# Cross-attention of a decoder layer: two alternating pairs of score banks, contexts by couples of key tiles, the row maximum over couples of keys, and the rotation in pieces

## What was changed

- Scores alternate between banks 0, 1 and 2, 3; a tile's product is of the difference to the tile two before it, and the maximum is added to the first two tiles. The tiles go in six couples and one single: scores of two tiles, then contexts of two tiles.
- The maximum goes over 836 couples of keys instead of 1608 columns: one product of the first key, one of the gap between the two keys (`kgap`). ScalarE writes the gap's positive part to SBUF, and one VectorE operation adds it to the first product and takes the maximum. A group has 8 such rounds of 418 columns, in one pair of banks (6, 7), 11 rounds ahead of the group in which they run.
- The rotation of a batch is cut in six pieces, put behind GpSimd's adds of two groups; the combined sum moves from GpSimd to VectorE.
- Query projections, sums, key transposes and the transposed maximum share bank 5; queries have three buffers; the projection comes before the group's fifth couple. Some small tables move, or are loaded later.

```diff
-CW = 402
-NCHUNK = QT * 2
+HEAD = 6
+CW = 418
+NW = 2 * CW
+ROUNDS = QT
+AHEAD = 11
+GROUPS = 7
+SLOTS = 8
...
-        late = """... KD.2 M.15 MX.0 W.1 KD.3 W.2
-                  MT.0 MR.0 QP.1 W.3"""
+        late = """... KD.2 M.15 W.1 QP.1 KD.3
+                  MT.0 MR.0 M.16 W.2 M.17 W.3 M.18 M.19 M.20 M.21"""
...
             def scores(g, kt):
+                bank = 2 * (n % 2)
-                if n:
-                    pe.wait_ge(s_exp, n)
+                if n >= 2:
+                    pe.wait_ge(s_exp, n - 1)
...
-                        last = mm(ps[0:m, half, :], w[rows, b % 2, at], q[rows, g % 2, :],
-                                  start=kt == 0 and w is dhi and q is qhi, stop=kt > 0 and q is qlo, skip_group_check=True)
-                if kt == 0:
+                        last = mm(ps[0:m, bank + half, :], w[rows, b % 2, at], q[rows, g % 3, :],
+                                  start=kt < 2 and w is dhi and q is qhi, stop=kt >= 2 and q is qlo, skip_group_check=True)
+                if kt < 2:
...
+            def max_chunk(r, keys):
+                g, i = divmod(r, ROUNDS)
+                b, (t, part) = g // UNITS, divmod(i, 2)
+                if keys is kgap:
...
+                    if r:
+                        pe.wait_ge(s_mrd, r)
+                else:
+                    pe.wait_ge(s_above, r + 1)
...
+                    last = mm(ps[:, 6 + half, 0:CW], qhi[rows, g % 3, t * P:(t + 1) * P], keys[rows, b % 2, at],
+                              start=True, stop=True)
...
             for g in range(G):
-                for kt in range(KT):
-                    scores(g, kt)
...
+                for k in range(GROUPS):
+                    if k == 4:
+                        r = round_in(g, 4)
+                        if g + 2 < G:
+                            project_queries(g + 2, 0)
+                        if r is not None:
+                            max_chunk(r, kgap)
+                        if g + 2 < G:
+                            project_queries(g + 2, 1)
+                        if r is not None:
+                            max_chunk(r, khi)
+                    r = round_in(g, slot_of(k))
+                    for kt in tiles_of(k):
+                        scores(g, kt)
+                    if r is not None:
+                        max_chunk(r, kgap)
+                    if k == 0:
+                        if g:
+                            context(KT * g - 2)
+                            context(KT * g - 1)
+                    elif k < HEAD:
+                        context(KT * g + 2 * k - 2)
+                        context(KT * g + 2 * k - 1)
+                    else:
+                        context(KT * g + KT - 3)
+                    if k == 1 and g:
                         add_up(g - 1)
...
+                    if r is not None:
+                        max_chunk(r, khi)
+                    if key_job(g, k) is not None:
+                        prepare_keys(g // UNITS + 1, key_job(g, k))
+                    if k == 5 and g + 1 < G:
                         transpose_max(g + 1)
...
+            def above_zero(r):
+                act.wait_ge(s_mch, 2 * r + 1)
+                if r:
+                    act.wait_ge(s_mrd, r)
+                acts(above[:, :, :], ps[:, 6:8, 0:CW], ACT.Relu).then_inc(s_above, 1)
...
-            def rotate(b):
...
+            def rotate(b, piece):
...
             for g in range(G):
-                if g:
-                    combine(g - 1)
-                for kt in range(1, KT, 2):
-                    add_odd(g, kt)
-                    if kt == 5 and g:
+                for k in range(1, HEAD):
+                    add_odd(g, 2 * k + 1)
+                    if k == 3 and g:
                         norm(g - 1)
-                if g % UNITS == 0 and g // UNITS + 1 < B:
-                    rotate(g // UNITS + 1)
+                    if g // UNITS + 1 < B:
+                        if g % UNITS == 0:
+                            rotate(g // UNITS + 1, k - 1)
+                        elif g % UNITS == 1 and k == 1:
+                            rotate(g // UNITS + 1, 5)
...
+            def larger_of_pairs(r):
+                g, i = divmod(r, ROUNDS)
+                t, part = divmod(i, 2)
+                dve.wait_ge(s_mch, 2 * r + 2)
...
+                for half in range(2):
+                    q = half * (QT // 2) + t
+                    before = mxs[:, g % 2, 0, q:q + 1] if part else -3.0e38
+                    ins = V.tensor_tensor_reduce(out=above[:, half, :], in0=ps[:, 6 + half, 0:CW], in1=above[:, half, :], scale=1.0,
+                                                 scalar=before, op0=ALU.add, op1=ALU.max,
+                                                 accum_out=mxs[:, g % 2, part, q:q + 1])
+                ins.then_inc(s_mrd, 1)
...
             for g in range(G):
...
+                    if k == 2 and g:
                         reciprocal_sum(g - 1)
...
+                    if k:
+                        add_even(g, 2 * k)
+                    elif g:
+                        combine(g - 1)
+                    if r is not None:
+                        larger_of_pairs(r)
...
+                    if k == 5 and g + 1 < G:
                         max_rows(g + 1)
```

More of the change, by code:

```diff
@@ L104, in build @@
         est = big[:, 15872:16384]
-        corr = big[:, 16384:16896]
+        above = part(16896, 16896 + NW, a=2)
+        bvo_sb = part(18432, 18944, a=2)
+        corr = big[:, 24064:24576]
+        rank = part(24576, 24576 + TT * E, a=TT)
+        ones64 = big[:, 24704:24768]
+        gate_sb = big[:, 24768:24768 + KD * E]
         kraw = sb("kraw", [P, KT, DC])
@@ L138, in build @@
         rt = big[:, 17000:17000 + 6 * TT * E].rearrange("p (a t e) -> p a t e", a=6, t=TT)
-        rs = sb("rs", [P, 6, TT])
+        rs = part(24800, 24800 + 6 * TT, a=6)
         cmb = part(18000, 18000 + TT * E, a=TT)
@@ L180, in build @@
         for i, j in enumerate(bank_jobs):
-            bank_of[j] = i % 8 if j in early else i % 3
+            bank_of[j] = i % 8 if j in early else i % 5
             filled[j], before[j] = i + 1, user.get(bank_of[j])
@@ L266, in build, with tiles_of, round_in, slot_of @@
         PAIRS = NE // 2 - 1
[L267 to L276, removed]
+        PIECES = ((0, 1, 2, 3), (4, 5, 12), (6, 7, 8, 9), (10, 11))
+        KEYS_AT = {(1, 0): 0, (1, 4): 1, (1, 6): 2, (2, 0): 3, (2, 4): 4, (2, 6): 5, (3, 0): 6, (3, 4): 7}
+        def tiles_of(k):
+            return (2 * k, 2 * k + 1) if k < HEAD else (KT - 1,)
+        def round_in(g, slot):
+            r = SLOTS * g + slot + AHEAD
+            return r if r < ROUNDS * G else None
+        def slot_of(k):
+            return k if k < 4 else k + 1
+        def key_job(g, k):
+            return KEYS_AT.get((g % UNITS, k)) if g // UNITS + 1 < B else None
         def kgroup(i):
@@ L289, in keys_read, with misc_free @@
                 eng.wait_ge(s_klo, 4 * (b - 1) + i - 3)
-            elif i >= 0:
-                eng.wait_ge(s_khi, 4 + 8 * (b - 1) + i + 1)
+            elif i >= 2:
+                eng.wait_ge(s_kgap, 2 * (b - 1) + i - 1)
+            else:
+                eng.wait_ge(s_khi, 4 + 6 * (b - 1) + i + 1)
+        misc = [("QP", 0), ("QP", 1), ("MT", 0)]
+        for g in range(G):
+            for k in range(GROUPS):
+                if k == 1 and g:
+                    misc.append(("SUM", g - 1))
+                if k == 4 and g + 2 < G:
+                    misc.append(("QP", g + 2))
+                if key_job(g, k) is not None:
+                    misc.append(("KP", 8 * (g // UNITS + 1) + key_job(g, k)))
+                if k == 5 and g + 1 < G:
+                    misc.append(("MT", g + 1))
+        misc.append(("SUM", G - 1))
+        def misc_free(eng, user):
+            n = misc.index(user)
+            if n == 0:
+                return
+            kind, u = misc[n - 1]
+            if kind == "QP":
+                eng.wait_ge(s_qlo, u + 1)
+            elif kind == "MT":
+                eng.wait_ge(s_mrow, u + 1)
+            elif kind == "SUM":
+                eng.wait_ge(s_rec, u + 1)
+            else:
+                keys_read(eng, u // 8, u % 8)
         block = es.enter_context(nc.Block())
@@ L339, in _ @@
                         sp.dma_start(mneg[row:row + 1, :].rearrange("o (t q) -> o t q", t=QT // 2).bitcast(f32),
-                                     mrow[4 * half:4 * half + 4, n % 2, part, :].bitcast(f32)).then_inc(s_mq, 16)
+                                     mrow[4 * half:4 * half + 4, part, :].bitcast(f32)).then_inc(s_mq, 16)
             sp.wait_ge(s_pv, KT * G)
@@ L369, in fresh_bank, with key_transposes @@
                     evacuated(pe, before[j])
-            def key_transposes(out_bank, keys, i):
-                for n, kt in enumerate(kgroup(i)):
+            def key_transposes(out_bank, keys, tiles):
+                for n, kt in enumerate(tiles):
```

(174 more changed lines are left out.)

217 lines of the change are left out of this document (93 added, 124 removed).

## The computation

```python
# b=4, s=256, DIM_Q=256, H=16, K=128, D_C=64, R=64, l=1601
q_hk = (hidden_q @ Wq.T).reshape(b, s, H, K)
q_big = jnp.einsum('bshk,hkq->bshq', q_hk, w_kc_q)
sin, cos = _rope_tables(l, D_C, kv_c.dtype)
kv_rope = kv_c * cos[None] + _rotate_half(kv_c) * sin[None]
q_r = jnp.einsum('bshq,hqr->bhsr', q_big, W_qr)
k_r = jnp.einsum('bld,hdr->bhlr', kv_rope, W_kr)
scores = jnp.einsum('bhsr,bhlr->bhsl', q_r, k_r)
attn = jax.nn.softmax(scores, axis=-1)
ctx_c = jnp.einsum('bhsl,bld->bhsd', attn, kv_rope)
ctx_lat = jnp.einsum('bhsd,hkd->bshk', ctx_c, w_kc_kv)
out = ctx_lat.reshape(b, s, H * K) @ Wo.T
```

## Where the time went without the edit

| | |
|---|---|
| median of 3 runs | 973.73 us (971.3 to 974.46) |
| profiled execution, its own time | 973.28 us |
| its span, 12,862 instructions | 971.4 us |
| PE (TensorE matmul) busy | 893.7 us, 92% |
| DVE (VectorE) busy | 588.2 us, 61% |
| ACT (ScalarE) busy | 394.0 us, 41% |
| POOL (GpSimd) busy | 349.6 us, 36% |
| mean granted TensorE clock | 0.985 of full speed |

### Profiler output for the unedited kernel

How to read it: one execution, slowest core, us unless ns; L and a number is a source line. 1 busy time by engine, 2 the same in 40 slices (tenths; PEclk the granted TensorE clock), 3 DMA queues, 4 the chain that set the end, 5 groups by cost and what they waited for, 6 DMA issues and landing times.

```text
span 971.4 us, 12862 instructions
## 1 busy us (share of the span) xinstructions
PE 893.7 (92%) x4784; PEld 510.2 (53%) x4784; DVE 588.2 (61%) x784; ACT 394.0 (41%) x526; POOL 349.6 (36%) x169
## 2 busy tenths in 40 slices
PE   6899896999996999996999999999999999999998
PEld 3576542434433434432444434333587777777776
DVE  3547674686783876784776876784345444444444
ACT  3234443444443454442444444445325333333332
POOL 0400066544447543547443543544311121212120
PEclk9999997999997999998999999999999999999999
DMA  9120000000000000000000000000110111111111
GB/s 307 66 88 1 19 1 1 1 1 1 19 1 1 1 1 1 19 1 1 0 1 2 1 2 1 0 2 0 38 38 22 56 39 55 43 52 56 38 38 44
DMA packets 8879, 25.70 MB, mean 26 GB/s; under 512 B 1440, under 2 KB 1952, under 8 KB 8736
## 3 DMA queue, kind: packets, MB, share of 16 engines
q1 hardware_dynamic: 8832, 25.06, 7.8%
HBM read 23.87 MB, written 1.05 MB: 26 GB/s over the span
## 4 chain that ended last, share of the span: by engine, by line
PE 71%; DVE 10%; POOL 6%; ACT 5%; issue 5%; DMA 1%; SPq 1%; ACTq 0%; DVEq 0%; POOLq 0%
PE ps L393 14%; PE ps L652 13%; PE ps L413 12%; PE ps L676 8%; DVE mxp L1105 4%; PE ps L449 4%; ACT big L781 3%; PE ps L620 3%; DVE big L1133 2%; PE ps L429 2%; PE ps L664 2%; PE ps L540 2%; PE ps L462 2%; POOL big L1015 1%; PE ps L374 1%
## 5 line engine op out<-in xcount | busy, mean ns | idle before, releaser
L781 ACT ACTIVATE big<-ps 128x1024 f32<-128x1024 f32 (+1 forms) x208 | 212.8, 1023 | 279.3 <-PE ps L393 251.3
L1105 DVE TENSOR_REDUCE mxp<-ps 128x2 f32<-128x804 f32 x256 | 246.3, 990 | 112.2 <-PE ps L449 111.3
L413 PE MATMUL ps<-big,kvn 128*64 128x512 f32 (+1 forms) x832 | 226.3, 622 | 0.2 <-ACT big L781 0.2
L1015 POOL TENSOR_TENSOR big<-big 128x1024 f32<-128x1024 f32 x64 | 156.9, 2452 | 156.1 <-ACT big L781 156.1
L393 PE MATMUL ps<-arr 64*128 64x512 f32 (+1 forms) x1248 | 202.4, 429 | 7.4 <-ACT big L781 6.1
L393 PEld LDWEIGHTS ps<-arr 64*128 64x128 f32 (+1 forms) x1248 | 100.3, 183 | 168.1 <-ACT big L781 112.6
L652 PE MATMUL ps<-arr 128*128 128x512 f32 x600 | 146.1, 392 | 0.3 <-issue 0.2
L1133 DVE TENSOR_TENSOR big<-big 128x1024 f32<-128x1024 f32 (+1 forms) x80 | 108.8, 1360 | 32.5 <-ACT big L781 32.5
L652 PEld LDWEIGHTS ps<-arr 128*128 128x128 f32 x600 | 109.6, 189 | 21.4 <-issue 0.4
L1043 POOL TENSOR_TENSOR arr<-big,arr 128x768 fp32r<-128x768 f32 x25 | 45.8, 1832 | 203.3 <-ACT arr L888 203.3
L449 PE MATMUL ps<-arr 64*128 64x402 f32 x512 | 86.1, 370 | 26.8 <-DVE mxp L1105 26.5
(11 more groups left out here) (139 smaller groups left out, 741.1 us busy)
## 6 DMA issues: line engine op xcount, KB each, us to landing
big<-in_ffw SPq DMA_DIRECT2D x25, 448.0 KB, 3.2
big<-in_wq SPq DMA_DIRECT2D x4, 512.0 KB, 14.0
big<-in_wo SPq DMA_DIRECT2D x4, 512.0 KB, 6.0
kraw<-in_ctxk SPq DMA_DIRECT2D x4, 416.0 KB, 3.3
big<-in_wkcq SPq DMA_DIRECT2D x4, 384.0 KB, 13.2
x_sb<-in_x SPq DMA_DIRECT2D x2, 512.0 KB, 6.5
arr<-mrow SPq DMA_DIRECT2D x64, 2.0 KB
out<-x_sb SPq DMA_DIRECT2D x4, 256.0 KB, 2.1
```

The costliest lines, as they stand in the source:

```text
L413: last = mm(ps[64 * r:64 * r + 64, 2, :], kvn[0:m, (g // UNITS) % 2, kt, 0, :], probs[0:m, n % 4, r * 512:r * 512 + 512], start=kt == 0, s ...
L781: acts(probs[0:m, n % 4, :].rearrange("p (h q) -> p h q", h=2), ps[0:m, 0:2, :], ACT.Exp).then_inc(s_exp, 1)
L1015: nc.gpsimd.tensor_tensor(accP, accP, probs[:, n % 4, :], ALU.add).then_inc(s_addP, 1)
L1105: V.reduce_max(mxp[:, part, :, t], ps[:, bank:bank + 2, 0:CW], AX.X).then_inc(s_mrd, 1)
```

## Measured

New time over old: 1.0443, so slower.

The changed kernel takes 1016.5 us (median of 4 runs, 1012.77 to 1017.24) against 972.51 us of the kernel before (median of 4 runs): a ratio of 1.0443, interval 1.0409 to 1.0476. It is 4.4% slower, where 916 us and "faster" were predicted. The profiled execution took 1012.77 us, its span 1011.0 us.

A forecast was written before the change was run, and what follows sets the result against it. The prediction took TensorE to bound the cross-attention, with waits on top. Savings of 31 + 34 + 20 less 27 us added gave 58 us off, so 916 us, range 888 to 952, with 93% for faster.

The forecast's parts named there:

- TensorE bounds the cross-attention: Cross-attention stretch: TensorE bounds the time, and what else shows is time in which it is kept waiting.
- The maximum: 20 us off: TensorE's 21 us of waits for VectorE reductions: a round costs VectorE 1.2 us instead of 1.98, 20 us off.
- The other side: Fused operation at 1186 ns for 512: rounds of 4.6 us, bank pair paces groups, about 985 us; slower given 5%.
- The rotation: GpSimd's rotation in pieces, combining on VectorE: three TensorE waits of 7.45 us and slow matmuls go, 31 us off.
- Scores and contexts by couples: TensorE in cross-attention: a couple of tiles saves switches into scores and contexts, 0.35 us, 96 times, 34 us off.
- 15 us for the maximum's rows: Maximum's rows reach scores with one key tile and no query projection between: 1 us added for each of 15 groups.
- 6 us for a longer start: Start ahead of the groups: a round passes ScalarE and has only one pair of banks, 6 us added.
- 6 us for second additions and wider chunks: TensorE's path: a second addition of the maximum and wider chunks, 6 us added.

## Looking back

### Why the prediction was wrong

The main cause of the slower kernel is the order of two pieces of work on VectorE. In the third couple of every group but the first, VectorE takes the reciprocal of the last group's sums, and an addition, before it reduces a round of the maximum that lies ready. It waits for ScalarE's estimate of that reciprocal, which ScalarE does only after the couple's second exponential. Meanwhile the maximum's only pair of banks is full, and TensorE, whose next matmuls stand behind a product for these banks, stops for 3.55 us in the group looked at (4.4 us at most), then runs slow: eight context matmuls took 3.68 us instead of 1.94 us, at a granted clock of 0.50 instead of 1.00. With the reciprocal put behind the round, and nothing else moved, the changed kernel took 943.3 us instead of 1016.5 us, 3.3% faster than the kernel before instead of 4.4% slower. The two profiled executions are 67 us apart. TensorE's waits for the maximum gave 47 us of it (57.7 to 10.8 us), and matmuls at the full clock most of the rest: TensorE's busy time fell by 19.6 us with the same matmuls, and the groups two to nine, seven of which had run at a mean granted clock of 0.92 to 0.96, all ran at 1.00.

The kernel before had the same order (reciprocal ahead of the reductions of its tile), and lost little by it. In a group looked at, VectorE waited 1.11 us for the estimate, and TensorE 0.73 us behind it:

```profile
420.75 0.69 DVE L1140 TENSOR_TENSOR big<-big,ps 128x512 f32<-128x512 f32 x1 [1.11 <-ACT big L809]
...
423.60 0.45 PE L449 MATMUL ps<-arr 64*128 64x402 f32 x2 [0.73 <-DVE mxp L1105]
```

Its chunks went to two pairs of banks in turn, and the estimate stood behind one exponential instead of two with a positive part between them. That this is why it lost little follows from the traces and was not tried.

Point by point:

- *TensorE bounds the cross-attention, and what else shows is waiting.* Right, before and after: TensorE was busy for 92% and 90% of the span.
- *The maximum: 20 us off, because a round costs VectorE 1.2 us instead of 1.98.* This is the step that failed. The durations were right (0.59 and 0.65 us for an operation, 0.08 us for the accumulator read behind it, which overlaps the next operation, so that a round took 1.1 to 1.2 us; 864 ns for ScalarE's part). What was read wrong is what the wait consists of: it was taken to shrink with VectorE's busy time, but it hangs on what stands ahead of a reduction in VectorE's order (shown by the move of the reciprocal) and on how many chunks TensorE can put down meanwhile (read from the code, not tried). Both could be seen beforehand: in the profile, 13.2 us in which VectorE waited for the estimate, and in the change, the one pair of banks. In place of 20 us off, the waits grew by 32 us and took the clock with them, for which nothing had been set down. With the reciprocal moved they came to 10.8 us, 15 us less than before: most of the forecast saving was there.
- *The other side: the fused operation might run like the scalar-tensor one, 1186 ns for 512 columns, and the pair of banks would pace every group at 985 us.* The condition did not hold, and the slower end came by another way, through the same pair of banks. The slow operation reads both inputs from SBUF (1103 ns for 512 columns after the change, 2.15 ns a column), the fused one reads one of them from PSUM (591 ns for 418, 1.41 ns a column). The Trainium skill, "Vector Engine (DVE) Microarchitecture Reference", section "Points that are easy to get wrong", says that the scalar-tensor-tensor operation halves its throughput with two SBUF sources that are not bf16. The trace agrees with that as far as it goes: a plain addition that also reads both inputs from SBUF took 1.21 us for 1024 columns, 1.18 ns a column. That the place of the inputs, and not the operation, makes the fused one faster was not tried.
- *The rotation, one long piece of GpSimd's work for which TensorE waits 7.45 us three times: 31 us with the slow matmuls behind it.* These waits did go. With the reciprocal moved, the three long groups of the changed kernel take 34.5 us instead of 44.7, 31 us together, and are level with the other groups; the other parts of the change act in these groups too, and no run took the rotation's part out of the changed kernel. What the pieces are worth depends on the rest: in the kernel before, the pieces alone gained 7 us, and with the combined sum on VectorE 10 us, as TensorE's waits for the maximum rose from 25.9 to 38.4 us (39.1 with the moved sum). In a stretch looked at, one of VectorE's additions ran beside an add and a piece of GpSimd and took 2.74 us, and the reductions behind it came late (before, 2.08 us at most; in the mean 1.49 us instead of 1.36). That explains a part only: groups without a piece grew as well, and the cause of that stays open. The Trainium skill, "SBUF — State Buffer", section "Who interferes with whom", says that a VectorE operation with two SBUF inputs contends with a GpSimd operation that reads SBUF; the longer additions agree.
- *Scores and contexts by couples, for fewer switches of TensorE between the two: 0.35 us a couple, 34 us.* No run had the couples alone. By the traces the direction is right, the size too large. In one group of the kernel with the reciprocal moved, five couples took 25.4 us, less 5.0 us for the sums, the projection with its extra round and a wait: 4.09 us each, with two chunks. In one group of the kernel before, tiles with one chunk and no wait took 2.16 us each, 4.32 us for two. That is an estimate of 0.23 us a couple, 22 us for 96. The second chunk of a round now stands between contexts and scores and bears a switch itself (0.39 us in the chain of the changed kernel, where the first takes 0.19 us).
- *On the path: 15 us for the maximum's rows, 6 us for a longer start, 6 us for second additions and wider chunks.* The DMA waits came to 13.9 us (1.3 us before). The start was mis-sized: 10.2 us in the changed kernel, where 11 rounds go one after the other through ScalarE, VectorE and one pair of banks, and TensorE is busy 27.4 of 36 us at a mean granted clock of 0.91 (25.7 of 27 us at 1.00 before). In the kernel with the reciprocal moved, whose start is the same, it was 14.9 us, at a clock of 0.86. The second additions and wider chunks were not measured by themselves.

With the order on VectorE right, the kernel took 32 us less than the kernel before. In the profiled executions, where it is 28 us, the first 15 groups took 38 us less, 31 of them in the three long groups; the last group and what follows took 4 us less, and the start 15 us more. With the order wrong, 67 us of waits and slow matmuls stand against all this.

### What to carry to other kernels

When two buffers become one, go through everything that stands ahead of the operation that empties it, in that engine's own order, and ask what each of them waits for: in the groups looked at, a wait for ScalarE's estimate cost TensorE 0.73 us with two pairs of banks and 3.55 us with one, where the wait itself had also grown, from 1.11 to 3.55 us. Put work that waits for another engine behind work whose data lie ready, unless somebody needs it sooner. A saving read from one kernel (the rotation's 31 us) is worth what the kernel around it leaves of it: the pieces gained 7 to 10 us in the kernel before, while the groups in which they act came down by 31 us in the changed kernel with the order right.

### What the runs showed that was not expected

A stop of 3.55 us once a group cost nearly half as much again in slow matmuls: behind it eight context matmuls took 3.68 us instead of 1.94, at a granted clock of 0.50, and seven of the eight groups from the second to the ninth ran at a mean of 0.92 to 0.96. With the reciprocal behind the round, and 31 shorter waits of up to 1.3 us left, the nine groups looked at held 1.00, but for 0.98 in the first.
